# Two weight units per transfer in a fused FFN and quantized-linear kernel

**Trace summary.** One profiled execution on the slowest core, in us unless ns is written; L12 is line 12 of the kernel. 1 busy time (PEld: TensorE's weight loads), 2 busy tenths in 40 slices (PEclk: granted clock), 3 DMA queues, 4 the chain that ended last, 5 costly groups with the idle time before them and its releaser, 6 DMA issues.

```text
span 1742.7 us, 28097 instructions
## 1 busy us (share of the span) xinstructions
PE 1731.0 (99%) x7995; PEld 1444.2 (83%) x7995; DVE 1427.7 (82%) x2976; ACT 624.3 (36%) x928; POOL 157.8 (9%) x300
## 2 busy tenths in 40 slices
PE   8999999999999999999999999999999999999999
PEld 6788888888888888888888888888888888888887
DVE  6799887987988897887988897897988887886553
ACT  5343333224433334224333333234333333222331
POOL 5001001011000001011000010011000000000000
PEclk9999999999999999999999999999999999999999
DMA  6766545555555545455555545455544445445553
GB/s 178 228 191 187 174 142 171 161 165 153 178 174 169 178 142 178 147 170 154 176 179 167 167 145 179 155 165 156 162 144 148 144 154 176 146 145 185 193 193 103
DMA packets 177680, 288.60 MB, mean 166 GB/s; under 512 B 22274, under 2 KB 121554, under 8 KB 176674
## 3 DMA queue, kind: packets, MB, share of 16 engines
q1 hardware_dynamic: 164538, 254.81, 46.0%
q0 software_dynamic: 12640, 31.53, 7.4%
q10 hardware_dynamic: 432, 1.57, 0.2%
HBM read 266.00 MB, written 43.71 MB: 178 GB/s over the span
## 4 chain that ended last, share of the span: by engine, by line
PE 95%; SPq 2%; DMA 1%; DVE 1%; issue 0%; ACT 0%; ACTq 0%
PE gate_ps L1362 9%; PE gate_ps L1363 9%; PE gate_ps L1364 9%; PE up_ps L1362 8%; PE up_ps L1364 8%; PE up_ps L1363 8%; PE t_wide L1363 6%; PE t_wide L1362 6%; PE t_wide L1364 6%; PE out_ps L1363 6%; PE out_ps L1362 6%; PE out_ps L1364 6%; PE gate_ps L1392 2%; PE up_ps L1392 2%; PE gate_ps L1509 1%; PE t_wide L1509 1%
## 5 line engine op out<-in xcount | busy, mean ns | idle before, releaser
L671 ACT ACTIVATE w_hi<-w_raw 128x1024 fp32r<-128x1024 f32 (+2 forms) x329 | 330.1, 1006 | 770.6 <-DMA w_raw<-w_in 193.3
L948 DVE TENSOR_TENSOR w_lo<-w_raw,w_hi 128x1024 fp32r<-128x1024 f32 x297 | 363.4, 1224 | 149.2 <-ACT w_hi L671 145.2
L1066 DVE COPY_PREDICATED room<-q_mask,code_ps 128x256 f32<-128x256 uint8 (+1 forms) x840 | 363.4, 483 | 2.9
L1362 PE MATMUL gate_ps<-x_both,w_hi 128*128 128x512 f32 (+1 forms) x704 | 274.2, 390 | 0.2 <-DVE w_lo L948 0.2
L1060 DVE TENSOR_SCALAR q_mask<-room,thr 128x256 uint8<-128x256 f32 (+1 forms) x840 | 273.8, 368 | 0.7
L1363 PE MATMUL gate_ps<-x_both,w_hi 128*128 128x512 f32 (+1 forms) x704 | 274.1, 389 | 0.0
L1364 PE MATMUL gate_ps<-x_both,w_lo 128*128 128x512 f32 (+1 forms) x704 | 273.1, 388 | 0.0
L1362 PE MATMUL up_ps<-x_both,w_hi 128*128 128x512 f32 x664 | 258.6, 390 | 0.9 <-DVE w_lo L948 0.9
L1364 PE MATMUL up_ps<-x_both,w_lo 128*128 128x512 f32 x664 | 258.4, 389 | 0.0
L1363 PE MATMUL up_ps<-x_both,w_hi 128*128 128x512 f32 x664 | 258.3, 389 | 0.0
L1364 PEld LDWEIGHTS gate_ps<-x_both,w_lo 128*128 128x128 f32 x704 | 132.3, 188 | 27.9
(11 more groups left out here) (195 smaller groups left out, 2328.6 us busy)
## 6 DMA issues: line engine op xcount, KB each, us to landing
w_raw<-w_in SPq DMA_DIRECT2D x265, 512.0 KB, 3.8
w_raw<-weff_scratch SPq DMA_DIRECT2D x32, 512.0 KB, 4.2
b_raw<-bgu_gathered SPq DMA_DIRECT2D x170, 96.0 KB, 2.0
b_raw<-bgu_gathered SPq DMA_DIRECT2D x255, 64.0 KB, 2.1
bgu_gathered<-bgu_in SPq DMA_DIRECT2D x24, 352.0 KB
x_scratch<-x POOLq DMA_DIRECT2D x32, 256.0 KB, 3.8
out<-x SPq DMA_DIRECT2D x31, 256.0 KB, 2.1
room<-x_in SPq DMA_DIRECT2D x26, 256.0 KB, 2.9
```

The costliest lines, as they stand in the source:

```text
L671: return nc.scalar.activation(dst, src, ACT.Copy)
L948: done = nc.vector.tensor_tensor(by_tile(w_lo, c % SLOTS), raw_by_tile(c, last), f32(by_tile(w_hi, c % SLOTS)), ALU.subtract)
L1066: add(lambda: nc.vector.copy_predicated(target, q_mask[:, 2 * (i % 3) + chain, 0:width], code_of.to_broadcast([P, width])), after=0, befor ...
L1362: mm(out_ap, w_hi_ap, m_hi, start=start, stop=False)
```

**Timings so far.**

| what | value |
|---|---|
| median of 3 runs | 1744.14 us |
| profiled execution, its own time | 1744.3 us |
| its span in the trace | 1742.7 us |
| TensorE busy | 1731.0 us (99%) |
| VectorE busy | 1427.7 us (82%) |
| ScalarE busy | 624.3 us (36%) |
| DMA queue of SyncE, share of 16 engines | 46.0% |
| TensorE in the steady stretch, lora pair to lora pair (841.83 to 853.45 us) | 11.62 us |
| lora pairs at the start of group 3 begin at | 811.93, 818.43 us |
| TensorE busy in 20 to 80 us | 54.6 of 60 us |
| TensorE busy in 812 to 1012 us | 200.0 of 200 us |
| VectorE busy in 812 to 1012 us | 172.1 of 200 us |

**Task.**

```python
def layer0(x, ...):                       # x (32, 64, 1024), F = 2752
    gate = x @ W_gate.T + lora(x, A_gate[idx], B_gate[idx]) * 0.5
    up   = x @ W_up.T   + lora(x, A_up[idx],   B_up[idx]) * 0.5
    act  = silu(gate) * up
    return act @ W_down.T + lora(act, A_down[idx], B_down[idx]) * 0.5
def layer1(x, ...):
    delta = lora_B @ lora_A * 0.5
    normalized = (weight + delta) / exp(scale_log)      # groups of 128
    w_eff = codebook[searchsorted(thresholds, normalized)] * exp(scale_log) + delta
    return x @ w_eff.T
x = x + layer0(x)
x = x + layer1(x)
```

**Patch.** For the 18 pairs of units 8 and 9 to 42 and 43 of each group, one transfer of 1 MB fills both raw buffers. It is issued when all units before the pair have been split, where each of the two transfers of 512 KB waited for the unit two before its own. ScalarE waits for the whole of the transfer ahead of the even unit. The loads of adapter rows and the gathers keep their order; the load of unit 8 of the first group, which stood between gathers of the opening, moves behind them.

```diff
+F_PAIRS = 18
...
+            def load_two(c, half, src):
+
+                wait(w_split, half * 2 + c)
+                sp.dma_start(w_raw[:, 0:2, :], src.rearrange("a p n -> p a n")).then_inc(pair_loaded, 16)
...
-                if b == 3:
-                    load_unit(8, 0, w_in[8 - U_P, :, :])
...
+                    elif c < 8 + 2 * F_PAIRS:
+                        if c % 2 == 0:
+                            load_two(c, half, w_in[c - U_P:c - U_P + 2, :, :])
...
                 def pairs(i):
                     for k in range(16):
                         done = first_group and i == 0 and k == 0
-                        if not done:
-                            load_unit(8 + k, half + i * 8,
-                                      w_in[bass.ds(i * 16 + (8 + k - U_P), 1), :, :].rearrange("a p n -> (a p) n"))
+                        if k % 2 == 0:
+                            load_two(8 + k, half + i * 8, w_in[bass.ds(i * 16 + (8 + k - U_P), 2), :, :])
...
+            def round_two(c, pairs_before, k):
+
+                act.wait_ge(pair_loaded, 16 * (pairs_before + (k // 2 + 1)))
+                copy(by_tile(w_hi, c % SLOTS), raw_by_tile(c, False)).then_inc(w_rounded, 1)
...
+                def round_next(i, at, k):
+                    if 8 + at * 8 + k < 8 + 2 * F_PAIRS:
+                        round_two(8 + at * 8 + k, g * F_PAIRS + i * 4, k)
+                    else:
+                        round_unit(8 + at * 8 + k, half)
```

More of the change, by code:

```diff
@@ L176, in build @@
         b_first_last_copied, b_second_last_copied = sem("b_first_last_copied"), sem("b_second_last_copied")
+        pair_loaded = sem("pair_loaded")
         b_loaded, q_loaded, q_ab_loaded = sem("b_loaded"), sem("q_loaded"), sem("q_ab_loaded")
@@ L671, in copy @@
                 return nc.scalar.activation(dst, src, ACT.Copy)
+            def round_two(c, pairs_before, k):
+                act.wait_ge(pair_loaded, 16 * (pairs_before + (k // 2 + 1)))
+                copy(by_tile(w_hi, c % SLOTS), raw_by_tile(c, False)).then_inc(w_rounded, 1)
             def round_unit(c, half, last=False):
-                act.wait_ge(w_loaded[c % 2], 16 * (half + (c // 2 + 1 + MORE_LOADS - (c % 2 == 0))))
+                less = F_PAIRS if c >= 8 + 2 * F_PAIRS and not last else 0
+                act.wait_ge(w_loaded[c % 2], 16 * (half + (c // 2 + 1 + MORE_LOADS - less - (c % 2 == 0))))
                 if not last and (is_ad(c) or is_a(c % U_FFN)):
@@ L764, in opening @@
             def opening(g, first=False):
-                base, half = g * U_FFN, g * (U_FFN // 2)
+                base, half = g * U_FFN, g * (U_FFN // 2 - F_PAIRS)
                 def done(v):
@@ L834, in pairs @@
                         if not late:
-                            round_unit(8 + at * 8 + k, half + (i - at) * 4)
+                            round_next(i, at, k)
                         if k == 0:
@@ L875, in down @@
             def down(g, last):
-                base, half = g * U_FFN, g * (U_FFN // 2)
+                base, half = g * U_FFN, g * (U_FFN // 2 - F_PAIRS) - (F_PAIRS if last else 0)
                 for it in range(2):
@@ L892, in second @@
             def second(g, last):
-                base, half = NG * U_FFN + g * HT, NG * (U_FFN // 2) + g * (HT // 2)
+                base, half = NG * U_FFN + g * HT, NG * (U_FFN // 2 - F_PAIRS) + g * (HT // 2)
                 for v in range(HT):
```

**Estimate beforehand.** TensorE, busy 99%, was taken to bound the kernel; 9 us in the first opening, 3 in the other three and 1 of drift made 13 us, giving 1757 us, with 1747 to 1773 us in 8 of 10 cases.

**Outcome.** Change in run time: +2.5%.

The changed kernel takes 1788.29 us, the median of 3 runs (1784.25 to 1791.14), against 1744.14 us: a ratio of 1.0251, 95% interval 1.0237 to 1.0265. That is 44 us more, where 13 were forecast. The profiled execution took 1784.25 us, with a span of 1782.6 us, 39.9 us more than before. It is the fastest of the three, and all that follows divides these 39.9 us; no trace divides the 4 us more of the median run.

A forecast was written before the change was run, and what follows sets the result against it.

The forecast's parts named there:

- The direction: Whole kernel: slower by over 0.2%, chance 0.83; within 0.2% 0.14; faster by over 0.2% 0.03.
- the series of waits: Each pair: odd unit's split, 1 MB load, ScalarE's rounding, even unit's split run in series, as both buffers must be empty.
- What bounds the kernel: Whole kernel: TensorE, busy 99% of the span; only weight units or adapter row blocks coming too late cost or save time.
- The length of a round: Each pair: 1 MB lands in 5.2 to 5.7 us, odd to even split 7.5 to 8 us, VectorE's cycle 11.3 to 11.9.
- The first opening: First group, units 8 to 11: later unit 8 load, then the same series a pair later, 9 us in sum.
- The other openings: Other three groups: pair load waits for unit 7's split, adapter split about 4 us later against 3 lead, 1 us each.
- In the steady stretch I expect nearly no cost: Steady pairs: VectorE's cycle of 11.3 to 11.9 us about matches TensorE's 11.6; nearly no cost, but no lead regained.
- one microsecond of drift: Added to the openings' costs: a little drift, the 1 in the sum 9 + 3 + 1 = 13 us.
- The case of 1780 us: Much worse case: landing over 6 us, every one of 72 pairs 0.5 us longer, some 1780 us; no chance given.

**Why the prediction was wrong.**

The forecast was 1757 us, in a range from 1747 to 1773; it took 1788.29. The direction and the series of waits held; the size did not. In what follows the even and the odd unit are the first and the second of a pair, a split is VectorE's step that makes the remainder, a round is the time from one pair's odd split to the next pair's, and a stretch of the kernel loses what TensorE's adapter products there start later than in the kernel before, against the start of the stretch.

**The main cause.** The kernel loses its time because ScalarE may round the even unit only when the whole 1 MB has landed, after 5.3 us in place of 3.7. This landing stands in series with a rounding, VectorE's two splits and its quantization steps before the next load can go, and that series took nearly all the 11.6 us that TensorE needs for a pair. With two transfers of 512 KB issued at the same moment, each unit rounded on its own landing, the kernel took 1747.3 us; with ScalarE made to wait for both of them it took 1809.2 us. With separate landings, what is left of the change (both buffers must be empty before a load goes, and unit 8's first load comes later) costs the 3.4 us between 1747.3 and 1743.8.

**What bounds the kernel** (TensorE at 99%, so only late units or adapter rows cost): right. TensorE's waits for the split of adapter rows went from 2.3 to 23.3 us.

**The length of a round** (1 MB lands in 5.2 to 5.7 us, odd split to even split 7.5 to 8 us): right. It measured 5.3 us, and a median of 7.8 us in the steady pairs.

**The first opening** (9 us, over units 8 to 11 of the first group): right, it lost 10.0, 0.6 of them before the first 1 MB load. Step by step: unit 8's split was forecast to end at 58.3 us and ended at 57.45; unit 9's near 61, and ended at 61.28; the split of adapter rows near 73, and ended at 73.73. That the last one came so near was in part luck: the load ahead of it took 7.0 us to its rounding and not 5.2 to 5.7, and VectorE needed 3.1 us from unit 10's split to the end of the adapter split, where the forecast leaves it 4 or more. With units 8 and 9 of this group put back alone it lost 4.9 us. **The other openings** (1 us each): right, they lost 1.2, 1.1 and 1.5 us.

**The step that failed: "In the steady stretch I expect nearly no cost"**, which used one round of 11.3 to 11.9 us for all 18 pairs of a group and allowed one microsecond of drift. The runs showed 26.1 us there, in two parts.

- The last two pairs of each group lost 17.9 us in all. The code has 12 quantization steps behind a split there and 9 elsewhere, so the way from the even to the odd split is 4.7 us in place of 3.8 and the first of the two rounds 12.5 to 12.8 us, over the 11.62 us of a pair on TensorE. The second was 13.2 to 16.1 us; its load, which met GpSimd's transfers, took 6.1 to 7.2 us to its rounding, and in group 4 it was also issued 2.8 us late. Of the last end's 6.2 us, 1.7 are TensorE at half its clock behind its wait of 4.25 us. With the steps spread as elsewhere, the kernel took 1775.3 us (one run), and three of the four ends lost 2.3 us in place of 11.7; the rounds were shorter there and the last load came in sooner too, and the share of each isn't shown. With only these two pairs loaded as before it took 1773.6 us. The stretch that the forecast read its round from holds none of them.
- The steady pairs of groups 2 to 4 lost 8.2 us. A round that on average just fits has no lead to spend, and the loads beside GpSimd's transfers took 6.2 us in place of 5.3; 5.1 of the 8.2 us lie in the two products behind such a load. The forecast took a median landing for a quantity of which the late ones count. No run moved GpSimd's transfers by themselves, so that they make these loads late is an argument from the traces.

Together 10.0 + 3.9 + 8.2 + 17.9 = 40.0 us, the 39.9 us between the two spans. The range was too narrow on the upper side for the same reason. The case of 1780 us was named, with every pair 0.5 us longer; a time of that size came about otherwise: in over half of the pairs TensorE lost under 0.15 us, and in twelve 1.1 to 7.1 us each.

The Trainium skill, DMA: Bandwidth & Descriptors, section Rules for kernel authors, asks for at least 1 MiB per DMA for the highest bandwidth. This case agrees: 1 MB landed in 5.3 us and 512 KB in 3.7 us, so more bytes a microsecond came in by the larger one, and where both halves had to be waited for, the kernel with one transfer was 21 us faster than with two. But bandwidth was not what the series needed.

The Trainium skill, DMA: Bandwidth & Descriptors, section Issuing engines are not separate DMA queues, says that transfers issued by ScalarE, SyncE and GpSimd all run on the same 16 DMA engines and interleave. The trace fits that: with three or more issues of GpSimd near its own, a pair load took 6.2 us and not 5.3.

**What to carry to other kernels.**

Merging the transfers of two alternating buffers moves the first use from the landing of the first half to that of the whole; before doing so, write down the closed round of load, conversion and release, and compare it with the pace of the bound engine in every stretch, not only in the steady one. Where the round just fits, judge by its slowest instances: the shorter last pieces, the openings, the loads that meet another engine's transfers. If the order of issue must be merged, keep separate landings: two transfers with a semaphore each kept nearly all of the speed here.

**What the runs showed of the hardware.**

- One transfer of 1 MB over two buffers of 128 rows of 4 KB landed in 5.3 us (median of 72), one of 512 KB in 3.7 us (median of 121). The larger one takes 1.6 us more. The 512 KB transfers are those of other stages.
- Transfers of 64 KB, most of them issued right behind a 1 MB load on the same queue, took 3.9 us to land (median of 255), against 2.1 us in the kernel before.
- A 1 MB load of SyncE that meets the six transfers of GpSimd takes longer or not by its place among them. In the traces of the four kernels with 1 MB loads, the 29 loads issued from 1.25 us before to 0.37 us after the first of the six took 4.9 to 5.7 us to their rounding, and the 29 issued 0.41 to 1.45 us after it took 5.5 to 8.8 us (median 6.6). Still later it is mixed: 5.0 to 9.4 us. No run set this gap on purpose.
- TensorE's clock fell after its waits of 2.31, 3.41, 2.08 and 4.25 us in the changed kernel. The windows of TensorE (us, busy (x), granted clock, DMA share, GB/s), from one adapter product to the next, first behind the wait of 4.25 us in group 4, then behind that of 2.08 us in group 2:

```profile
1453.84:1467.16 13.32, 13.32 (x54) 0.87 0.38 116
...
661.70:675.00 13.30, 13.30 (x55) 0.87 0.36 113
```

The pair lasts 13.3 us in place of 11.6 with no wait in it. For 3.4 us the clock is at 1.2 GHz, with matmuls 0.43 us apart in place of 0.23, and then at 2.4 GHz again. The kernel before has one such stretch at 8 us, the changed one has it at 24 us; between 12 and 1740 us the kernel before has none. The changed kernel has four more, at 58, 75, 662 and 1454 us. They held TensorE up by 1.7 us each, yet only the last one's 1.7 us are part of the 40: the chain of waits in order of time runs over VectorE and loads past the first three, where the splits set the pace all the same, and over the slow matmuls themselves in the last (start us, us, what):

```profile
1455.18 0.43 PE gate_ps L1381
...
1458.45 0.23 PE gate_ps L1381
```

- The changed kernel's times spread over 7 us (1784.25 to 1791.14), those of the kernel before over 0.8 us in its three runs.
